# Part of the copies of turned row maxima given to VectorE in an attention block

**Trace summary.** How to read it: one execution, slowest core, us unless ns; L and a number is a source line. 1 busy time by engine, 2 the same in 40 slices (tenths; PEclk the granted TensorE clock), 3 DMA queues, 4 the chain that set the end, 5 groups by cost and what they waited for, 6 DMA issues and landing times.

```text
span 459.3 us, 25725 instructions
## 1 busy us (share of the span) xinstructions
PE 430.9 (94%) x11004; PEld 286.9 (62%) x11004; DVE 379.9 (83%) x841; ACT 386.6 (84%) x818; POOL 178.4 (39%) x508
## 2 busy tenths in 40 slices
PE   8798989999999999999999999899999999999970
PEld 4575557666666676666666675676666666767550
DVE  6797789798989988989888898799898998988017
ACT  5687878899999788898989897798998998989962
POOL 7575546659763222822531311125426111112101
PEclk9999999999999999999999999999999999999996
DMA  5454231122231200200202002000100100000000
GB/s 168 113 154 129 65 85 45 57 59 68 55 84 55 65 4 4 54 4 24 69 5 66 4 4 56 4 3 3 55 5 23 29 5 3 4 4 4 3 4 23
DMA packets 13169, 19.10 MB, mean 42 GB/s; under 512 B 2044, under 2 KB 9588, under 8 KB 13056
## 3 DMA queue, kind: packets, MB, share of 16 engines
q1 hardware_dynamic: 12408, 16.60, 13.4%
q0 software_dynamic: 416, 0.70, 0.8%
q10 hardware_dynamic: 232, 0.16, 0.1%
HBM read 11.63 MB, written 4.19 MB: 34 GB/s over the span
## 4 chain that ended last, share of the span: by engine, by line
PE 68%; ACT 15%; DVE 9%; issue 5%; DMA 1%; POOL 1%; ACTq 0%; DVEq 0%; POOLq 0%
PE t_bank L871 21%; PE t_bank L878 19%; PE s_all L852 19%; ACT probs L712 11%; DVE tile_max L1137 5%; ACT q_aug L729 3%; PE t_bank L938 1%; PE t_bank L818 1%; DVE masked_scores L1150 1%; PE t_bank L940 1%; DMA k_aug<-k_parts_dram 1%; DMA q2l_sb<-in_q2lT 1%; PE t_bank L930 1%; PE t_bank L960 1%; PE t_bank L949 1%
## 5 line engine op out<-in xcount | busy, mean ns | idle before, releaser
L712 ACT ACTIVATE probs<-t_bank 128x512 f32<-128x512 f32 (+3 forms) x640 | 318.1, 534 | 46.0 <-PE t_bank L871 30.3
L871 PE MATMUL t_bank<-q_aug,k_aug 99*32 99x512 bf16 (+3 forms) x2560 | 244.5, 349 | 8.2 <-ACT turned L725 2.9
L1137 DVE TENSOR_REDUCE tile_max<-s_all 128x2 f32<-128x1024 f32 x192 | 229.3, 1218 | 27.3 <-PE s_all L852 24.6
L852 PE MATMUL s_all<-k_aug,q_aug 72*32 72x512 bf16 (+3 forms) x2560 | 237.8, 349 | 3.7 <-DVE tile_max L1137 2.6
L878 PE MATMUL t_bank<-probs,v_head 128*32 128x128 f32 x4352 | 234.4, 272 | 1.7 <-POOL probs L538 0.6
L878 PEld LDWEIGHTS t_bank<-probs,v_head 128*32 128x32 f32 x4352 | 142.3, 110 | 62.5 <-issue 6.1
L852 PEld LDWEIGHTS s_all<-k_aug,q_aug 72*32 72x32 bf16 x2560 | 74.7, 96 | 38.4 <-DVE tile_max L1137 27.0
L871 PEld LDWEIGHTS t_bank<-q_aug,k_aug 99*32 99x32 bf16 x2560 | 75.5, 94 | 30.5 <-ACT q_aug L729 9.4
L1150 DVE CUSTOM_DVE_ANT_0 masked_scores<-s_all,mask 128x128 bf16<-128x128 f32 x192 | 85.8, 486 | 10.4 <-PE s_all L852 3.4
L538 POOL TENSOR_SCALAR_AFFINE_SELECT probs<-probs 128x512 f32<-128x512 f32 x64 | 40.8, 638 | 49.3 <-ACT probs L712 33.3
L526 POOL CAST max_parts<-neg_max 128x4 bf16<-128x4 f32 x63 | 12.2, 193 | 119.6 <-DVE neg_max L1156 119.3
(11 more groups left out here) (130 smaller groups left out, 249.5 us busy)
## 6 DMA issues: line engine op xcount, KB each, us to landing
q_aug<-q_parts_dram SPq DMA_DIRECT2D x14, 288.0 KB
k_aug<-k_parts_dram SPq DMA_DIRECT2D x42, 96.0 KB
k_aug<-k_aug SPq DMA_DIRECT2D x12, 108.0 KB
q_parts_dram<-q_parts SPq DMA_DIRECT2D x10, 128.0 KB, 2.5
k_parts_dram<-k_parts SPq DMA_DIRECT2D x10, 128.0 KB, 2.7
xT_sb<-in_xT SPq DMA_DIRECT2D x4, 256.0 KB, 3.6
x_sb<-in_x SPq DMA_DIRECT2D x16, 64.0 KB, 3.1
out<-z SPq DMA_DIRECT2D x3, 256.0 KB, 2.6
```

Of the source, the lines that this page charges most:

```text
L712: act.activation(probs[:, p + o:p + CW], used_bank(BANK_T[g])[:, o:CW], ACT.Exp).then_inc(t_exped, 1)
L852: mm = pe.matmul(s_bank[i % S_RING][m:m + COL, 0:w], q_aug[0:ROWS, u % Q_RING, r * BT + m:r * BT + m + COL], keys, start=True, stop=c > 0)
L871: mm = pe.matmul(bank[m:m + COL, o:CW], k_aug[0:MAXED, j // BC, h, j % BC * BT + m:j % BC * BT + m + COL], q_aug[0:MAXED, u % Q_RING, o:CW ...
L1137: dve.tensor_reduce(tile_max[:, u % M_RING, r:r + 2, cc], scores, AX.X, ALU.max).then_inc(s_reduced, 1)
```

**Old kernel.**

- time, median of 3 runs: 461.54 us (461.06 to 461.95)
- profiled execution: time, span: 461.04 us, 459.3 us
- busy over the span: PE, ACT, DVE, POOL: 430.9, 386.6, 379.9, 178.4 us
- granted clock of TensorE: 0.991 of full speed
- copies of turned maxima, L729 on ACT: 64 of 587 ns
- reduction of one bank, 128x512 f32, L1146 on DVE: 683 ns, from 20 to 66 us
- 40 to 50 us: busy PE, DVE, ACT: 8.86, 7.50, 8.42 of 10 us
- 20 to 66 us: DVE L1146 waited for PE L856: 5.7 us in 14 waits
- 20 to 66 us: PE L871 waited for ACT L725: 2.9 us in 4 waits

**Task.**

```python
Q = (hidden_states @ Wq.T).reshape(b, t, h, d)
latent_k = hidden_states @ Wk_down.T
latent_v = hidden_states @ Wv_down.T
q_lat = jnp.einsum('bthd,hdl->bthl', Q, q_to_latent)
logits = jnp.einsum('bthl,bsl->bhts', q_lat, latent_k) / math.sqrt(l)
logits = jnp.where(causal[None, None], logits, jnp.float32(-1e+30))
attn = jax.nn.softmax(logits, axis=-1)
ctx_lat = jnp.einsum('bhts,bsl->bhtl', attn, latent_v)
heads = jnp.einsum('bhtl,hld->bthd', ctx_lat, v_up)
out = heads.reshape(b, t, h * d) @ Wout.T
```

**Change tried.** Units 3, 5, 7, 9, 11, 13 and 15 (odd heads above 1 of chunk 0) have their turned maxima copied by VectorE; all others stay with ScalarE. VectorE does the copy in the same slot as ScalarE did, behind that slot's reductions. Each of the two engines counts its copies on a semaphore of its own, and TensorE waits for the one that belongs to the unit.

```diff
+    BY_VECTOR = [c == 0 and h % 2 == 1 and h > 1 for c, h in UNITS]
+    COPIES = [sum(BY_VECTOR[w] == BY_VECTOR[u] for w in range(u + 1)) for u in range(NU)]
...
+        max_copied_by_vector = sem("max_copied_by_vector")
...
-                if g in COPY_MAX_AT:
+                if g in COPY_MAX_AT and not BY_VECTOR[COPY_MAX_AT[g]]:
                     copy_max(COPY_MAX_AT[g])
...
+            def wait_max_copied(u):
+                pe.wait_ge(max_copied_by_vector if BY_VECTOR[u] else max_copied, COPIES[u])
+
             def claim(n):
 
                 kind, i = BANK_USES[n][1]
-                taken = {"t": t_exped, "q": rest_ready, "w": whole_copied, "v": values_copied, "m": max_copied,
+                if kind == "m":
+                    wait_max_copied(i)
+                    return used_bank(n)
+                taken = {"t": t_exped, "q": rest_ready, "w": whole_copied, "v": values_copied,
...
                 if j == 0:
-                    pe.wait_ge(max_copied, u + 1)
+                    wait_max_copied(u)
...
+            def copy_max(u):
+                dve.wait_ge(max_turned, u + 1)
+                dve.tensor_copy(q_aug[MAX_ROW:MAXED, u % Q_RING, :],
+                                used_bank(BANK_M[u])[TURN_ROW:TURN_ROW + PARTS, :]).then_inc(max_copied_by_vector, 1)
+
...
                 if g == START:
                     split_first_max()
+                if g in COPY_MAX_AT and BY_VECTOR[COPY_MAX_AT[g]]:
+                    copy_max(COPY_MAX_AT[g])
```

**After the run.** New time over old: 1.0078, so slower.

The changed kernel takes 466.28 us (median of 9 runs, 463.8 to 472.32) against 461.95 us for the kernel before. The ratio is 1.0078, with a 95% interval of 1.0042 to 1.0113, so the change costs 1.9 to 5.2 us. The ratio is that of the means, without the run of 472.32 us, which was in a second, slower state, so it differs from the quotient of the two medians.

What follows compares the result with a forecast made beforehand. No engine is full in chunk 0; the chain through TensorE, stopped by late copies or work behind them on ScalarE, sets the pace. +1.0 - 0.8 - 0.3 + 0.2 = +0.1 us; predicted 461.5 us, between 459.8 and 463.2.

Steps and rivals of the forecast that it cites:

- The stretch and the mechanism: Chunk 0, no engine full: the chain runs mostly through TensorE, only copies at which it waits count; later chunks only shift.
- Unit 3 costs 1.0 us: Chunk 0: VectorE's copy stands after four reductions and a negation, about 27.7 to 28.3, so the score tile starts 1.0 us later.
- Unit 5 adds nothing: Chunk 0, same full stretch of VectorE as unit 3: its delay overlaps with that one, so nothing is added.
- Unit 9 gives 0.8 us: Chunk 0: TensorE's 0.83 us stand behind ScalarE's copy and sums goes, as VectorE copies before the first score tile; 0.8 us back.
- Units 7 and 11 give nothing: Chunk 0: moving these two units' copies to VectorE neither gains nor costs time.
- Unit 13 costs 0.2 us: End of chunk 0: the copy on VectorE stands between chunk 1's longer reductions and costs 0.2 us.
- unit 15 gives 0.3: End of chunk 0: same bank wait as unit 9, but chunk 1's longer reductions precede VectorE's copy; only 0.3 us gained.
- ScalarE's freed 4.1 us: Seven 587 ns copies leave ScalarE; rival: exponentials move forward, about 460.0 us; faster by over 0.2% had chance 0.33.
- A copy on VectorE takes 0.65 us: Each moved copy on VectorE: 0.65 us assumed, from the 683 ns of a reduction of as many columns.

**Why the prediction was wrong.**

The prediction was 461.5 us, no change, with 459.8 to 463.2 as its range. The measured ratio is 1.0078, 466.28 us. The main cause: VectorE works off its list in order, and each copy stands behind the reductions of its slot. With the change TensorE waits 4.6 us for VectorE's copies in chunk 0, at five of the seven, and saves only 1.5 us of waiting for ScalarE. An equally long piece of work put at the same seven places on VectorE, on which nothing waited, left the time as it was (ratio 1.0002, 0.9981 to 1.0023), so it is TensorE's waiting for the copies and not the load. From ScalarE's copy of unit 2 to its copy of unit 16 chunk 0 took 3.5 us longer, and 3.2 us of these lie around units 3, 5, 13 and 15 (in the stretch from the even unit's copy before to the one behind). That VectorE works off its list in order is also what the Trainium skill says in "PSUM — Partial Sum Buffer", section "Engine vs sequencer instructions": the queues of ScalarE, VectorE and GpSimd are strictly first in, first out. The trace agrees, since unit 3's turned maxima were there at 28.65 us and VectorE took them up at 30.20 us, when the reductions ahead were done.

- **The stretch and the mechanism** were right: only places where TensorE waits count, and the later chunks only shift. From the copy of chunk 1's first unit to the end it took 395.6 us before and 396.2 us after.
- **Unit 3 costs 1.0 us.** About right: TensorE waited 1.40 us, and the stretch around this unit grew by 1.26 us.
- **Unit 5 adds nothing, since its delay overlaps with unit 3's.** Wrong, a term that was put at nothing. Each of the two stops TensorE anew, because VectorE doesn't catch up in between: unit 5 made TensorE wait 0.84 us, and the stretch around it grew by another 0.60 us. With only units 3 and 5 moved chunk 0 lost 1.36 us.
- **Unit 9 gives 0.8 us.** The mechanism was right and the size off. The wait of TensorE for ScalarE's sums went there, but a wait of 0.23 us for VectorE's copy came in its place, and the stretch won 0.49 us.
- **Units 7 and 11 give nothing.** TensorE waited for neither copy, and the stretch around unit 7 grew by only 0.16 us. That around unit 11 grew by 0.62 us, with a stop of 0.78 us at one score tile for which the profile shows no releaser; the kernel before had 0.09 us there. Stops of 0.63 to 1.05 us at the same tile came in three other kernels with these copies on VectorE, but one of 0.73 us also came near there with all copies on ScalarE and five turns three slots earlier, so a stop there needs no copy on VectorE. In all five profiles a transfer of 16 KB of instructions landed 0.1 to 0.6 us before the stop ended. Whether that is the cause is open.
- **Unit 13 costs 0.2 us, and unit 15 gives 0.3.** The largest error. Both copies stand behind a reduction of 1024 columns that takes 1.23 us and begins when the turn is just being made. I had named these long reductions, but not set their end and the 0.7 us of the copy against the time at which the score tile would be wanted. TensorE waited 1.03 and 1.09 us, and the two stretches grew by 1.01 and 0.37 us.
- **ScalarE's freed 4.1 us** might have drawn the exponentials forward, the prediction's way to a faster kernel. It did not: ScalarE waited for TensorE 13.6 us instead of 4.8 us in chunk 0.
- **A copy on VectorE takes 0.65 us.** It took 0.687 us, against 0.587 us on ScalarE. By the formulas of the Trainium skill, "VectorE: DVE Perf Modes", section "The TRN2 errata — SBUF-src ops pay a fixed extra latency per instruction", an estimate for 512 elements from PSUM is 658 ns on VectorE and 570 ns on ScalarE; the traces show 4 and 3% more. The 0.1 us between the engines is small beside the waits.

The sum was to be +0.1 us and came out at +3.5 us in chunk 0. Could the same exchange have won? With the reductions of chunk 0 cut to 32 columns, so that VectorE had little in the way, moving the copies made the stretch of units 5, 7 and 9 0.55 us shorter, while with the real reductions it became 0.27 us longer. So the lag of VectorE makes the difference there. Unit 11's stretch lost 0.86 us even so, with a stop of 1.05 us of the unexplained kind, and units 13 and 15, whose long reductions were not cut, lost 1.37 us as before. For unit 3 the cut reductions show nothing, as the granted clock of TensorE was 0.50 (1.2 GHz) just ahead of it in that run; there the cause is read from the trace alone.

What is not settled is whether a better place exists. Putting each copy one slot earlier gave back only 1.2 of the 3.5 us, because VectorE then stood 5.1 us for the turns and TensorE waited for its reductions instead. Turning five of the maxima three slots earlier took away the waits at the first score tiles of their units, but 1.6 us of waits stayed, because the turned maxima hold a PSUM bank that TensorE soon wants back. In the changed kernel itself all five waits stand at the first score tile of the copied unit.

**What to carry to other kernels.**

Before moving a short step to a less busy engine, look at what stands ahead of it in that engine's order at that moment and at when its reader will stand waiting: the busy shares (83% for VectorE, 84% for ScalarE) said nothing of that. A step that closes a round trip between two engines should go to an engine that is level with its producer, not to one that runs some tiles behind; each such step can stop the reader anew, so count them singly and don't let them overlap on paper. And a buffer that the step must empty can be a deadline of its own, which moves along when the producer is moved.

**What was not expected of the hardware.**

The start of the program comes in two lengths. The first eight matmuls of the projection took 1.06 us in the profile of the kernel before and 1.93 us in that of the changed one (timelines of TensorE):

```profile
5.12 1.06 PE L818 MATMUL t_bank<-xT_sb,wqT_sb 128*32 128x512 f32 x8
```
```profile
5.65 1.93 PE L828 MATMUL t_bank<-xT_sb,wqT_sb 128*32 128x512 f32 x8
7.35 1.93 PE L828 MATMUL t_bank<-xT_sb,wkh_sb 128*32 128x512 f32 x8
9.94 1.07 PE L828 MATMUL t_bank<-xT_sb,wqT_sb 128*32 128x512 f32 x8
```

The short form came in three of ten profiles and the long one in seven, among them two with all copies on ScalarE in their old places. The granted clock from 4 to 12 us is 1.00 in all ten profiles, so it doesn't tell the two forms apart, and TensorE's idle time before (0.28 to 0.66 us in the long form, 0.32 to 0.68 in the short) doesn't sort them either. ScalarE's first copy started at 18.0 to 18.3 us after the one and at 19.9 to 20.4 us after the other. Differences of times under 2 us therefore had to be read from stretches behind the start.
